# The softmax shift in two bf16 parts instead of three, in an eight-core transformer kernel

**Trace summary.** How to read it: one execution, slowest core, us unless ns; L and a number is a source line. 1 busy time by engine, 2 the same in 40 slices (tenths; PEclk the granted TensorE clock), 3 DMA queues, 4 the chain that set the end, 5 groups by cost and what they waited for, 6 DMA issues and landing times.

```text
span 786.3 us, 8424 instructions; the slowest of 8 cores (770.6 to 786.3 us)
## 1 busy us (share of the span) xinstructions
PE 565.1 (72%) x2755; PEld 245.8 (31%) x2755; DVE 584.0 (74%) x1169; ACT 364.5 (46%) x649; POOL 144.0 (18%) x151
## 2 busy tenths in 40 slices
PE   3159677889853798699896776478447897999675
PEld 1102122324320432123332545157223322232235
DVE  6758984868485989388747967998768885774496
ACT  2104554566730265456768522644030475667431
POOL 4600540000120011000003532345310020000111
PEclk9556879999986888799999978669776799999987
DMA  5420022000033001400000000000031013000000
GB/s 132 82 79 1 1 81 82 1 2 1 1 90 99 1 2 38 124 2 2 1 2 1 1 0 1 1 0 1 1 118 43 1 55 109 1 1 2 1 0 28
DMA packets 21532, 23.38 MB, mean 30 GB/s; under 512 B 4624, under 2 KB 19056, under 8 KB 21488
## 3 DMA queue, kind: packets, MB, share of 16 engines
q1 hardware_dynamic: 21488, 22.84, 10.1%
HBM read 12.57 MB, written 9.96 MB: 29 GB/s over the span
## 4 chain that ended last, share of the span: by engine, by line
PE 38%; DVE 29%; DMA 10%; issue 9%; SPq 5%; ACT 5%; POOL 2%; DVEq 0%; ACTq 0%; POOLq 0%
DVE nm L621 9%; PE ps L431 8%; PE ps L389 8%; PE ps_core L408 7%; DMA K<-parts 5%; DMA Q<-maxT 3%; DMA parts<-work 3%; SPq L347 3%; DVE work L205 2%; SPq L337 2%; PE ps L362 2%; PE ps L681 2%; DVE work L903 2%; PE ps L698 2%; ACT work L510 1%
## 5 line engine op out<-in xcount | busy, mean ns | idle before, releaser
L621 DVE TENSOR_REDUCE nm<-ps 128x1 f32<-128x512 f32 x384 | 251.7, 685 | 107.8 <-PE ps L389 105.2
L510 ACT ACTIVATE work<-ps_core 128x512 f32<-128x512 f32 x384 | 215.5, 596 | 140.3 <-PE ps_core L408 138.7
L389 PE MATMUL ps<-K,Q 112*128 112x512 bf16 x384 | 166.8, 439 | 82.6 <-DMA K<-parts 49.2
L408 PE MATMUL ps_core<-Q,K 115*128 115x512 bf16 x384 | 152.6, 408 | 15.7 <-ACT work L510 8.5
L431 PE MATMUL ps<-work,vx 128*16 128x512 f32 x768 | 106.9, 630 | 2.1 <-ACT work L510 1.9
L389 PEld LDWEIGHTS ps<-K,Q 112*128 112x128 bf16 x384 | 38.2, 101 | 177.7 <-DVE nm L621 107.0
L195 POOL TENSOR_SCALAR ln_var<-ln_mv 128x4 f32<-128x4 f32 x22 | 4.8, 219 | 429.1 <-DVE ln_mv L187 354.6
L408 PEld LDWEIGHTS ps_core<-Q,K 115*128 115x128 bf16 x384 | 36.9, 100 | 121.2 <-ACT work L510 80.5
L909 DVE TENSOR_TENSOR_SCAN work<-work 128x512 f32<-128x512 f32 x32 | 53.5, 1673 | 0.9
L870 POOL TENSOR_TENSOR work<-work 128x512 f32<-128x512 f32 x32 | 40.6, 1269 | 44.9 <-DVE work L909 44.9
L781 PE MATMUL ps<-work,s_sel 96*128 96x512 bf16 x64 | 23.2, 435 | 28.6 <-DVE work L903 22.3
(11 more groups left out here) (182 smaller groups left out, 755.8 us busy)
## 6 DMA issues: line engine op xcount, KB each, us to landing
parts<-work SPq DMA_DIRECT2D x12, 384.0 KB, 3.2
Q<-parts SPq DMA_DIRECT2D x24, 192.0 KB
K<-parts SPq DMA_DIRECT2D x24, 192.0 KB
parts<-work SPq DMA_DIRECT2D x12, 256.0 KB, 3.2
parts<-work SPq DMA_DIRECT2D x12, 128.0 KB, 3.2
Q<-maxT SPq DMA_DIRECT2D x96, 3.0 KB
x<-in_x SPq DMA_DIRECT2D x2, 256.0 KB, 3.8
out<-x SPq DMA_DIRECT2D x2, 256.0 KB, 2.7
```

What stands on the lines that cost most here:

```text
L389: pe.matmul(k.bank(f % 2), k.Q[h % 2][0:PRODUCTS, h // 2, t * P:(t + 1) * P], k.K[0:PRODUCTS, h // 2, :], start=True, stop=True).then_inc( ...
L408: pe.matmul(k.core_bank(n % CORE_BANKS), k.K[0:ROWS, h // 2, kt * P:(kt + 1) * P], k.Q[h % 2][0:ROWS, h // 2, :], start=True, stop=True).t ...
L510: act.activation(k.pr[:, u % PROBS, :], k.core_bank(u % CORE_BANKS), ACT.Exp, scale=SOFTMAX_SCALE)\
L621: dve.tensor_reduce(k.nm[:, t, g, place:place + 1], k.bank(max_bank("scores", n)), AX_X, ALU.max)\
```

**Timings so far.**

- timed executions: 783.7, 787.57, 787.63 us
- profiled execution, span of the slowest core (core 0): 786.3 us
- spans of the eight cores in it: 770.6 to 786.3 us
- TensorE matmul busy: 565.1 us (72%)
- VectorE busy: 584.0 us (74%)
- ScalarE busy: 364.5 us (46%)
- row maxima, L621, 384 tiles: 251.7 us busy, 685 ns each
- exponentials, L510, 384 tiles: 215.5 us busy, 596 ns each
- first scores L389 / second scores L408: 166.8 / 152.6 us busy
- chain of waits, by engine: PE 38%, DVE 29%, DMA 10%, issue 9%, SPq 5%, ACT 5%
- chain of waits, largest lines: L621 9%, L431 8%, L389 8%, L408 7%

**Reference program.**

```python
# 16 heads of 8 channels, 512 queries and keys; q and k normalised (a, b) and rotated (a)
scores = jnp.einsum('bqhd,bkhd->bhqk', q, k) * 8 ** -0.5
attn = jax.nn.softmax(scores, axis=-1)      # exp(score - row maximum) / sum
out = jnp.einsum('bhqk,bkhd->bqhd', attn, v)
```

**Change tried.** Each group's negated maximum is written as two bf16 numbers (the rounded value and the rounded remainder) instead of three. The fp32 remainder `nr` is no longer kept. Each head gets two extra rows in `Q` instead of three, and the second scores contract 114 rows instead of 115; the transposed tile has 8 rows instead of 12.

```diff
 PRODUCTS = HALF + SLOT
-ROWS = PRODUCTS + 3
+MAX_PARTS = 2
+ROWS = PRODUCTS + MAX_PARTS
 GROUPS = 4
 GH = H // GROUPS
-GROUP_MAX = 3 * GH
+GROUP_MAX = MAX_PARTS * GH
...
-            sp.dma_start(k.Q[row // 2][PRODUCTS:ROWS, h, :], k.maxT[g % 2][3 * row:3 * row + 3, :])\
+            sp.dma_start(k.Q[row // 2][PRODUCTS:ROWS, h, :], k.maxT[g % 2][MAX_PARTS * row:MAX_PARTS * (row + 1), :])\
                 .then_inc(k.max_rows.sem, 16)
...
-        parts = k.maxp[:, :, g, :].rearrange("p t (h j) -> p t h j", j=3)
-        nm, nr = k.nm[:, :, g, :], k.nr[:, :, g, :]
+        parts = k.maxp[:, :, g, :].rearrange("p t (h j) -> p t h j", j=MAX_PARTS)
+        nm = k.nm[:, :, g, :]
         yield A_SPLIT[g]
         dve.wait_ge(k.max_done.sem, k.max_done.at(l, GROUP_TILES * (g + 1)))
         k.q_step.done(dve.tensor_scalar(parts[:, :, :, 0], nm, -1.0, None, ALU.mult))
         yield A_SPLIT[g] + STEP
         dve.wait_ge(k.q_step.sem, k.q_step.n)
-        k.q_step.done(dve.scalar_tensor_tensor(out=nr, in0=nm, scalar=-1.0, in1=parts[:, :, :, 0], op0=ALU.mult,
-                                               op1=ALU.subtract))
-        yield A_SPLIT[g] + 2 * STEP
-        dve.wait_ge(k.q_step.sem, k.q_step.n)
-        k.q_step.done(dve.tensor_copy(parts[:, :, :, 1], nr))
-        yield A_SPLIT[g] + 3 * STEP
-        dve.wait_ge(k.q_step.sem, k.q_step.n)
-        dve.tensor_tensor(parts[:, :, :, 2], nr, parts[:, :, :, 1], ALU.subtract).then_inc(k.maxp_ready.sem, 1)
+        dve.scalar_tensor_tensor(out=parts[:, :, :, 1], in0=nm, scalar=-1.0, in1=parts[:, :, :, 0], op0=ALU.mult,
+                                 op1=ALU.subtract).then_inc(k.maxp_ready.sem, 1)
...
-    k.nm, k.nr = sb("nm", [P, NT, GROUPS, GH]), sb("nr", [P, NT, GROUPS, GH])
+    k.nm = sb("nm", [P, NT, GROUPS, GH])
```

**After the run.** New time over old: 0.9949, so faster.

With the shift in two parts the kernel took 781.98 us (median of 16 executions), against 786.17 us for the kernel before (16 executions): ratio 0.9949, 95% interval 0.9930 to 0.9968, that is 4.0 us less (2.5 to 5.5). In a few executions the cores of one die ran at a lower granted clock (in one of the kernel before 0.74 to 0.75, at 823.19 us), and all ratios and differences leave such executions out. The profiled execution has a span of 780.4 us.

What follows compares the result with a forecast made beforehand. VectorE's loop was taken as the limit where only maxima run, TensorE as nearly full where both kinds run. First groups 1.7 us plus later groups 1.7 us gave 3.4 us off 787.6: 784.2 us, range 780.5 to 788.5.

Steps and rivals of the forecast that it cites:

- 0.28 us a group: VectorE's loop of maxima: issue of cast and subtraction about 0.08 us each, plus the cast's 0.2 us trailing; 6.7 us at most.
- The first groups come through whole: First group of each of six attentions, where maxima alone set the pace: 1.7 us should come through whole.
- The row with VectorE idle for 0.22 us: Profile stretch soon after a split, VectorE waiting for TensorE; taken for the other 18 groups, to count only a third.
- A third comes through in the later groups: Other 18 groups, 5.0 us removed: VectorE still idles for TensorE after the split, so a third counted, 1.7 us.
- Nothing for the transfers: Extra rows from three to two, 115 to 114 array rows: same 512 columns and number of transfers, so nothing counted.
- a first term: Gain from VectorE's loops of maxima, first groups 1.7 us plus other groups 1.7 us: 3.4 us in all.
- The rival: Earlier maxima delay exponential scores and value products on TensorE; each attention gives back 0.9 us beyond its gain: 793 us; slower 0.07.

**Why the prediction was right in the total, and which of its terms missed.**

The change made the kernel 4.0 us faster, ratio 0.9949 (0.9930 to 0.9968). The main cause is the two short operations a group that left VectorE's loop of row maxima: with them alone removed and the third row still sent, the kernel took 782.84 us against 786.84, 3.9 us less (1.7 to 6.1), while with the row alone removed it took the same 786.84 us (2.7 us less to 1.7 us more). Between these two runs the means differ by 3.3 us (0.8 to 5.8).

- **The forecast, 3.4 us faster at 784.2 us.** Direction and size held (781.98 us, and the kernel before, measured beside it, at 786.17 us and not at 787.57). A gain of 0.51% (0.32 to 0.70%) lies on the border between the outcome that was given a chance of 0.55, within 0.5%, and the one that was given 0.38, faster by more. The lever was named rightly: small operations between two maxima lengthen VectorE's loop. That the terms added up to the right total is in part luck, as the next points show.
- **An operation costs what it shifts, not its recorded duration.** The forecast took 0.28 us a group out of starts and not 0.37 us out of the durations of the cast and the subtraction (two of 186 ns). The 0.28 us hold 0.20 us by which the cast trailed the operation it waited for, in the kernel before:

```profile
59.60 0.16 DVE L633 SCALAR_TENSOR_TENSOR nr<-nm,maxp 128x16 f32<-128x16 f32 x1
59.80 0.19 DVE L637 CAST maxp<-nr 128x16 bf16<-128x16 f32 x1
```

The next maximum started 0.28 us behind the first of these; in the changed kernel the second operation starts at 59.53 and the next maximum at 59.62, 0.09 us behind it. But that group gained 0.20 us, not 0.28, so the subtraction's 0.08 us gave nothing there. Behind it the two score banks set the pace: VectorE alone runs maxima 0.60 us apart, and now the three behind the split run 0.70 us apart. Two first-score matmuls of 512 columns take 1.21 us in this stretch and wait 0.19 us for a bank, 1.40 us for two. One takes 0.61 us here against 0.38 to 0.39 us later; the granted clock is 0.50, that is 1.2 GHz, from 43 to 62 us, with TensorE busy for 10.15 of the first 16 us, and 1.00, 2.4 GHz, from 110 to 126 us, with 11.44 us busy. From the timeline of the kernel before, and from its busy times (columns us, PE, PEld, DVE, ACT, POOL, granted clock, DMA share, GB/s):

```profile
58.34 1.21 PE L389 MATMUL ps<-K,Q 112*128 112x512 bf16 x2 [0.19 <-DVE nm L621]
```

```profile
43.00:59.00 16.00, 10.15 (x18) 1.75 (x18) 10.42 (x17) 0.00 (x0) 0.00 (x0) 0.50 0.19 72
59.00:62.00 3.00, 2.35 (x7) 0.56 (x7) 2.91 (x8) 0.07 (x1) 0.00 (x0) 0.50 0.00 0
110.00:126.00 16.00, 11.44 (x63) 2.95 (x62) 8.71 (x17) 10.26 (x20) 0.73 (x2) 1.00 0.47 154
```

- **"The first groups come through whole" failed.** The sum gave 1.7 us of 3.4 to the first groups of the six attentions, as stretches of maxima alone. Maxima run alone there only in the first sequence. In the second sequence the first group runs beside the first sequence's second scores and value products. With the operations alone removed, the stretch up to the eleventh maximum behind the split became 0.00 us shorter in all three attentions there, against 0.20, 0.09 and 0.20 us in the first sequence: 0.5 us in all instead of 1.7. Even in the first sequence it was less than the whole 0.28 us. The row with VectorE idle for 0.22 us, which the forecast used for the later groups, was in fact of such a first group, the second sequence's; after the change, and with the operations alone removed, VectorE idles there for 0.52 us, so everything taken out turned into idle time.
- **"A third comes through in the later groups" held, roughly, for what was removed.** Over 17 of the 18 later groups the loops of maxima became 1.8 us shorter with the operations alone removed, against the forecast's 1.7; over the 12 of them whose stretch stays within an attention it was 1.1 us of 3.4, a third. The row on which the forecast rested this share was not one of a later group, so that the share came out right is luck. It does not hold for what is added: five extra casts in each later group (18 us of loop) made the kernel 12.7 us slower (9.4 to 15.9), 0.70 of it, and five in each first group (6 us) 6.4 us slower (3.8 to 8.9), about all of it. A likely reason, seen at single splits only: what is added beyond the idle time passes through, while what is removed meets TensorE a few tenths of a microsecond further on.
- **"Nothing for the transfers" was probably the term that missed the other way.** The forecast gave them nothing, since the columns and the number of transfers stay the same. But an issue of the extra rows fell from 640 to 563 ns, and the second scores waited for these rows 8 to 12 times on a core instead of 19 to 22. Where only the row was removed, the second scores of the first group started 0.32 us sooner after the split in four of the six attentions, 1.3 us in all. The traces thus suggest 2.3 us from the loops of maxima and 1.3 us from the transfers, 3.6 us of the 4.0: a first term 1.2 us too large and a term left out of about the same size balanced each other. These are single executions, and the two kinds of stretch overlap in time, so the sum is an estimate. The timed runs agree that both count: the mean span of the eight cores fell by 3.5 us (2.2 to 4.7) with the operations alone removed and by 1.6 us (0.9 to 2.4) with the row alone removed. On the slowest core, the measure of the forecast, the operations are worth 1.7 to 6.1 us and the row at most 2.7. That the larger share is the operations' is shown, the exact division is open. With nine rows instead of three the kernel was 3.8 us slower (2.0 to 5.6), of which well under 1 us can be put to VectorE's longer writes.
- **The rival did not come.** It said that maxima that end sooner push back the exponential scores and value products on TensorE, and that each attention gives back more than it gains. In the changed kernel the last second score of each of the six attentions started 0.4 to 2.7 us earlier than before (mean of the eight cores), and TensorE was busy for 564.3 us, as before (565.1). A little was given back in three attentions, where the stretch from the first maximum to the last second score was 0.15, 0.56 and 0.71 us longer in this execution.

The Trainium skill, page "VectorE: DVE Perf Modes", section "Rules for kernel authors", advises to reduce the number of chained operations and not the semaphores between them. The advice to reduce their number agrees with the 3.9 us here. Its section "The DRAIN you can't avoid" says that the pipe is flushed after each operation, but that a next operation that is not held starts earlier. This trace agrees as to the difference: the cast, which waited for the operation before it, started 0.20 us behind it (59.60 and 59.80 in the kernel before), and a maximum that waited for nothing on VectorE started 0.08 us behind the cast (59.80 and 59.88). The same section says that in a chain of copies the semaphore costs nothing extra. No run here shows that, since none leaves the semaphore out between two operations of which one needs the other's result.

**What to carry to other kernels.**

Price a small operation by the starts around it, once where it waits for its neighbour (0.20 us here) and once where it doesn't (0.08 us), and then ask group by group what the other engine does next: where that engine is the slower one within three maxima, the gain can turn into idle time. Before a stretch is taken as "one engine alone", look whether the other sequence's work runs in it. Work of the same kind put in on purpose tells where a loop is tight, not what removal gives: in the traces the loops kept most of what was put in, but only 2.3 of the 6.7 us removed. The times do not resolve this difference: 0.70 (0.52 to 0.88) and about all of what was put in came through, and of what was removed 0.58 (0.25 to 0.91).

**What was unexpected of the hardware.**

The issue of a small DMA on SyncE's queue took 563 ns with two rows of 1 KB, 640 ns with three and 698 ns with nine: one row from two to three cost 77 ns, six more together 58 ns. No run here shows why the first step is the larger one.

How far apart a small operation writes its elements also shows in its record. With the parts written nine elements apart instead of three, the cast's record went from 186 to 203 ns and the subtraction's from 186 to 221 ns; with two it was 178 ns for the cast. The loop hardly noticed: the third maximum behind the first split came 2.37 us after it instead of 2.35.
